# Router front without an all-reduce on GpSimd, expert weights gathered beside the rows, and one more tile finished by halves

**Profile.** How to read it: one execution, slowest core, us unless ns; L and a number is a source line. 1 busy time by engine, 2 the same in 40 slices (tenths; PEclk the granted TensorE clock), 3 DMA queues, 4 the chain that set the end, 5 groups by cost and what they waited for, 6 DMA issues and landing times.

```text
span 487.5 us, 13260 instructions
## 1 busy us (share of the span) xinstructions
PE 438.4 (90%) x4330; PEld 393.0 (81%) x4330; DVE 312.7 (64%) x553; ACT 290.2 (60%) x607; POOL 295.8 (61%) x450
## 2 busy tenths in 40 slices
PE   6805969999999999999999999999999999999970
PEld 5504858898888888898898888888899899998860
DVE  3899753775676756657756756645556667775540
ACT  5706803767877778678678674545455555554530
POOL 5410175167777777777767777766666576565351
PEclk8955589999999999999999999999999999999996
DMA  8919416263363453332243431332232332002221
GB/s 285 393 39 364 168 45 227 85 156 55 116 155 66 110 152 67 113 49 41 45 64 120 64 57 24 55 66 46 38 52 46 52 47 46 24 24 46 26 33 19
DMA packets 18778, 44.85 MB, mean 92 GB/s; under 512 B 3963, under 2 KB 13245, under 8 KB 16541
## 3 DMA queue, kind: packets, MB, share of 16 engines
q0 software_dynamic: 13632, 17.71, 21.6%
q1 hardware_dynamic: 5008, 26.26, 14.8%
q10 hardware_dynamic: 77, 0.04, 0.0%
HBM read 35.60 MB, written 13.50 MB: 101 GB/s over the span
## 4 chain that ended last, share of the span: by engine, by line
PE 43%; POOL 19%; issue 14%; ACT 8%; DVE 7%; DMA 5%; POOLq 2%; DVEq 1%; SPq 0%; ACTq 0%
PE bank L1170 29%; PE bank L1204 7%; POOL out L575 6%; ACT area L721 3%; POOL area L554 2%; POOL bound L499 2%; DMA out<-area,cto 2%; DVE area L970 2%; ACT area L707 2%; ACT w_hi L675 2%; PE bank L1053 2%; ACT area L731 1%; PE bank L1126 1%; PE bank L1146 1%; DVE area L968 1%
## 5 line engine op out<-in xcount | busy, mean ns | idle before, releaser
L1170 PE MATMUL bank<-area,w_hi 128*128 128x256 f16 x1536 | 253.7, 273 | 3.4 <-DVE area L970 2.3
L1170 PE MATMUL bank<-area,w_lo 128*128 128x256 f16 x768 | 209.4, 273 | 0.0
L721 ACT ACTIVATE area<-bank,cprm 128x256 f32<-128x256 f32 (+1 forms) x264 | 132.4, 555 | 73.0 <-PE bank L1170 64.9
L1170 PEld LDWEIGHTS bank<-area,w_hi 128*128 x1536 | 149.7, 98 | 22.1 <-issue 4.9
L968 DVE CAST area<-area 128x512 f16<-128x512 f32 (+1 forms) x144 | 65.3, 453 | 131.2 <-ACT area L721 119.9
L575 POOL DMA_INDIRECT out<-area,cto x71 | 118.6, 1671 | 44.9 <-issue 26.3
L970 DVE TENSOR_TENSOR area<-area 128x512 f16<-128x512 f32 (+1 forms) x144 | 98.9, 687 | 5.0
L554 POOL DMA_INDIRECT area<-in_x,cfrom x65 | 69.5, 1070 | 38.5 <-POOL cfrom L549 27.9
L1204 PE MATMUL bank<-w_hi,area 128*128 x512 | 89.1, 273 | 1.0 <-DVE area L970 1.0
L1170 PEld LDWEIGHTS bank<-area,w_lo 128*128 x768 | 75.1, 98 | 8.7
L731 ACT ACTIVATE area<-area,cw 128x256 f32<-128x256 f32 x71 | 32.2, 499 | 74.2 <-DVE area L975 57.0
(11 more groups left out here) (203 smaller groups left out, 486.5 us busy)
## 6 DMA issues: line engine op xcount, KB each, us to landing
stage<-in_weights SPq DMA_DIRECT2D x10, 1024.0 KB, 6.9
area<-in_x SPq DMA_DIRECT2D x8, 512.0 KB, 8.2
out<-in_x SPq DMA_DIRECT2D x8, 512.0 KB, 13.7
w_lo<-in_weights SPq DMA_DIRECT2D x4, 1024.0 KB
w_hi<-in_weights SPq DMA_DIRECT2D x2, 1024.0 KB, 9.9
out<-area,cto POOLq DMA_INDIRECT x71
area<-in_x,cfrom POOLq DMA_INDIRECT x65
prm<-in_b SPq DMA_DIRECT2D x8, 128.0 KB, 11.3
```

The source lines that it names most:

```text
L721: ins = act.activation(to[:, m * T + u * wide:m * T + (u + 1) * wide], ps_h[layer][b][:, a * T + u * wide:a * T + (u + 1) * wide], ACT.Rel ...
L1170: ins = nc.tensor.matmul(banks[m // 2][:, (m % 2) * T + u * wide:(m % 2) * T + (u + 1) * wide], weight, xp[:, cols], start=(k == 0 and n = ...
```

**Old kernel.**

| what | value |
|---|---|
| median of 3 runs | 487.53 us (486.86 to 488.2) |
| the profiled execution's own time | 489.31 us |
| span of the profile | 487.5 us |
| mean granted TensorE clock | 0.95 of full speed |
| busy: TensorE matmul | 438.4 us (90%) |
| busy: VectorE | 312.7 us (64%) |
| busy: ScalarE | 290.2 us (60%) |
| busy: GpSimd | 295.8 us (61%) |

**Task.**

```python
var = jnp.mean(x * x, axis=-1, keepdims=True)
xn = rms_w * (x * jax.lax.rsqrt(var + EPS))
gate = xn @ wg_W + wg_b + (genre_embed @ gg_W + gg_b)
gate_w = jax.nn.softmax(gate, axis=-1)
topk_w, topk_i = jax.lax.top_k(gate_w, TOP_K)
cw = jnp.sum(jax.nn.one_hot(topk_i, E, dtype=x.dtype) * topk_w[..., None], axis=-2)
h1 = jax.nn.relu(jnp.einsum('bsh,ehm->bsem', x, W1) + b1)
h2 = jax.nn.relu(jnp.einsum('bsem,emn->bsen', h1, W2) + b2)
out_e = jnp.einsum('bsen,enh->bseh', h2, W3) + b3
x = x + jnp.einsum('bseh,bse->bsh', out_e, cw)
```

**Modification.**

- The largest square sum goes over the partitions by a diagonal matrix (ScalarE) and one fp32 matmul against ones, with a maximum on VectorE. The all-reduce on GpSimd is gone.
- The weight of each slot no longer goes through the one-hot matmuls. The softmax of all eight experts is written, 8 values a row, beside a copy of the input in DRAM (`x_ext`, 264 columns); a gather fetches row and weights together, and in each step GpSimd loads the expert's number and copies one column of the gathered rows (`copy_weights`) where it copied two columns of a table. Only the first 3 of 8 parts of the copy of the input into the output stay at the start; the other 5 are issued once the rows of tile 1 have landed.
- The one-hot tables are keyed by halves of 128 slots: the row table has 128 x 8 entries a batch instead of 256 x 8, the tile table 72 columns instead of 36, made for two batches at once, each with its own buffer; a batch is 8 matmuls of 72 columns instead of 16 of 108, with 4 idle matmuls behind it.
- Counts are summed over a row's positions before the matmul that counts per partition, and the chain of small instructions is put in another order.
- `parameters(0)` stands behind the first gather; the high and low parts of expert 1's weights are made in steps 0 to 2.
- Tile 34 (`LAST - 1`) is finished, weighed and added by halves, as the paired tiles are.

The core of the diff ("..." marks what is left out):

```diff
+    x_ext = nc.dram_tensor("x_ext", (N + 1, ROW), F32, kind="Internal").ap()
...
-LOWS_AT, SQUARES_AT, SUMS_AT, HIGHS_AT, PARAMETERS_AT = {0: 2, 1: 3}, {}, {}, {}, {0: 1}
+LOWS_AT, SQUARES_AT, SUMS_AT, HIGHS_AT, PARAMETERS_AT = {1: 2, 2: 3}, {}, {}, {0: 2, 1: 3}, {0: 1}
...
-            return i + pair(i)
+            return i + pair(i) + (1 if i > LAST - 1 else 0)
+
+        def by_halves(i):
+
+            return paired(i) or i == LAST - 1
...
             for n in range(OUT_PARTS):
-                rows = slice(n * N // OUT_PARTS, (n + 1) * N // OUT_PARTS)
-                sp.dma_start(out[rows, :], x[rows, :]).then_inc(s_out0, 16)
+                first, size = n * N // OUT_PARTS, N // OUT_PARTS
+                at_row = first + (1 if first >= N // 2 else 0)
+                sp.dma_start(x_ext[at_row:at_row + size, 0:H], x[first:first + size, :]).then_inc(s_ext, 16)
+            sp.dma_start(x_ext[N // 2:N // 2 + 1, 0:H], x[0:1, :]).then_inc(s_ext, 16)
+            sp.dma_start(x_ext[N // 2:N // 2 + 1, H:ROW], x[0:1, 0:E]).then_inc(s_ext, 16)
+
+            def copy_out(first, end):
+                for n in range(first, end):
+                    rows = slice(n * N // OUT_PARTS, (n + 1) * N // OUT_PARTS)
+                    sp.dma_start(out[rows, :], x[rows, :]).then_inc(s_out0, 16)
+
+            copy_out(0, OUT_EARLY)
...
                     if q == PLACES:
                         sp.wait_ge(s_xg[1], SUB * 16)
+                        copy_out(OUT_EARLY, OUT_PARTS)
...
             pool.tensor_tensor(rs.unsqueeze(2), four[:, :, 0:1], four[:, :, 1:2], ALU.add).then_inc(s_sums, 1)
             pool.wait_ge(s_rs, 1)
-            link(pool.tensor_scalar(wt[:, 0:J], rs, WSCALE, None, ALU.mult))
-            link(pool.tensor_tensor(wt[:, J:2 * J], ex[:, E * J:], wt[:, 0:J], ALU.mult))
-            link(pool.tensor_copy(values[:, 1, :], wt))
-            pool.tensor_tensor(values[:, 2, :], wt, values[:, 1, :], ALU.subtract).then_inc(s_wt, 1)
-            pool.wait_ge(s_norm, 1)
-            link(pool.partition_all_reduce(xmax_all, xmax, P, RED.max))
+            pool.tensor_tensor(je(dense), je(ex), over_e(rs), ALU.mult).then_inc(s_dense, 1)
+            pool.wait_ge(s_peak, 1)
             pool.tensor_scalar(xmax4, xmax_all, 4.0, None, ALU.mult)
             link(power_of_two(sx, xexpo, xmax_all))
             link(inverse(inv_sx, xexpo))
             pool.memset(prm[:, :, 3:4], 0.0).then_inc(s_sx, 1)
-            pool.wait_ge(s_whole, 1)
-            pool.wait_ge(s_order, 1)
-            link(parameters(0))
...
-                        out=xg[:, s, u, :], out_offset=None, in_=x,
+                        out=xg[:, s, u, :], out_offset=None, in_=x_ext,
...
             def copy_parameters(i, s):
+                experts = []
                 for u in range(halves_of(i) if paired(i) else 1):
                     e = pool.value_load(etile[0:1, bass.ds(name_at(i, u), 1)], min_val=0, max_val=E - 1)
                     ins = pool.tensor_copy(parameters_of(i, s, u), prm[:, :, :].rearrange("p e c -> p (e c)")
                                            [:, bass.ds(e * PRM, PRM)])
+                    experts.append(e)
                 ins.then_inc(s_prm, 1)
+                return experts
+
+            def copy_weights(i, s, experts):
+                pool.wait_ge(s_xg[s], gathered(i) * 16)
+                for u, e in enumerate(experts):
+                    label = pool.value_load(order[0:1, bass.ds(e, 1)], min_val=0, max_val=E - 1)
+                    us = slice(u, u + 1) if paired(i) else slice(0, SUB)
+                    ins = pool.tensor_copy(cw[:, s, us].unsqueeze(2), xg[:, s, us, bass.ds(label + H, 1)])
+                ins.then_inc(s_cw, 1)
...
-                    copy_parameters(i + 2, s2)
-                if not paired(i):
+                    experts = copy_parameters(i + 2, s2)
+                if not by_halves(i):
                     pool.wait_ge(s_y, 2 * i + 3)
                     pool.sem_inc(s_own, 1)
-                if not first:
+                if first:
+                    pool.wait_ge(s_out0, OUT_PARTS * 16)
+                else:
                     pool.wait_ge(s_add, i * SUB * 16)
                     pool.sem_inc(s_own, 1)
                 if next2:
-
-                    copy_columns(cw[:, s2, :], tab_w, i + 2, s_cw)
+                    copy_weights(i + 2, s2, experts)
                 add_rows(i, s)
...
+            pool.wait_ge(s_ext, (OUT_PARTS + 4) * 16)
             pool.wait_ge(s_from, 1)
+            experts_of = []
             for i in range(RING):
                 gather(i, i, tab_from[:, i * SUB:(i + 1) * SUB])
                 if i == 0:
+                    pool.wait_ge(s_whole, 1)
+                    pool.wait_ge(s_order, 1)
+                    link(parameters(0))
                     pool.wait_ge(s_names, 1)
                 if i < 2:
-                    copy_parameters(i, i)
+                    experts_of.append(copy_parameters(i, i))
+            for i in range(2):
+                copy_weights(i, i, experts_of[i])
             pool.wait_ge(s_tab, 1)
-            for i in range(2):
-                copy_columns(cw[:, i, :], tab_w, i, s_cw)
-            pool.wait_ge(s_out0, OUT_PARTS * 16)
             for i in range(TILES):
...
+            act.wait_ge(s_norm, 1)
+            act.activation(peaks, ident[:, :], ACT.Copy, scale=xmax).then_inc(s_diag, 1)
             act.wait_ge(s_diff, 1)
             act.activation(ex, cand_ex, ACT.Exp).then_inc(s_exp, 1)
-            for q in range(2 * FRONT):
-                squares(q)
-            for e in range(FRONT):
-                weight_scales(e)
-                high_parts(2 * e)
-                high_parts(2 * e + 1)
+            act.wait_ge(s_dense, 1)
+            for h in range(2):
+                first = h * (N // 2 + 1)
+                act.dma_start(x_ext[first:first + N // 2, H:ROW].rearrange("(p j) e -> p j e", j=J),
+                              je(dense)[h * P // 2:(h + 1) * P // 2]).then_inc(s_ext, 16)
+            squares(0)
+            squares(1)
+            weight_scales(0)
+            high_parts(0)
+            high_parts(1)
+            squares(2)
+            squares(3)
...
-            dve.tensor_tensor(sel16, oh1, oh2, ALU.add).then_inc(s_sel, 1)
-            dve.tensor_tensor(je(cand_ex[:, 0:E * J]), je(gate), over_e(m1), ALU.subtract)
-            dve.tensor_tensor(cand_ex[:, E * J:], m2, m1, ALU.subtract).then_inc(s_diff, 1)
-            bias_sums()
-            dve.wait_ge(s_ssq, J)
-            dve.tensor_reduce(xmax, ssq[:, :], AX.X, ALU.max).then_inc(s_norm, 1)
-
+            link(dve.tensor_tensor(rows(sel16), ej(oh1), ej(oh2), ALU.add))
+            with nc.allow_low_precision(reason="counts up to J are whole numbers"):
+                dve.tensor_reduce(rowtot, rows(sel16), AX.X, ALU.add).then_inc(s_sel, 1)
+            dve.tensor_tensor_scan(running, restart[:, :], sel16, 0.0, ALU.mult, ALU.add)
             dve.wait_ge(s_cnt, 1)
...
-            for b in range(2 * J // BATCH):
+            for b in range(BATCHES):
                 ns = slice(b * BATCH, (b + 1) * BATCH)
-                if b >= 2:
-                    dve.wait_ge(s_inv, b - 1)
-                dve.tensor_tensor(hot_r[:, b % 2], iota_r, row16[:, ns].unsqueeze(1).to_broadcast([P, T, BATCH]),
-                                  ALU.is_equal)
-                link(dve.tensor_tensor(hot_c[:, b % 2], iota_c[:, :, :].unsqueeze(1).to_broadcast([P, RUNS, TILES, RUN]),
-                                       tile16[:, ns].rearrange("p (g n) -> p g n", n=RUN).unsqueeze(2)
-                                       .to_broadcast([P, RUNS, TILES, RUN]), ALU.is_equal))
-                if b == 0:
-                    dve.wait_ge(s_wt, 1)
-                for g in range(RUNS):
-                    gs = slice(b * BATCH + g * RUN, b * BATCH + (g + 1) * RUN)
-                    ins = dve.tensor_tensor(hot_q[:, b % 2, g],
-                                            hot_c[:, b % 2, g].unsqueeze(1).to_broadcast([P, 3, TILES, RUN]),
-                                            values[:, :, gs].unsqueeze(2).to_broadcast([P, 3, TILES, RUN]), ALU.mult)
+                span = slice(b * BATCH, b * BATCH + SPAN)
+                hot_s = hot_c[:, b * BATCH // SPAN]
+                if b % 2 == 0:
+                    n_hot = mark(dve.tensor_tensor(
+                        hot_s, iota_c[:, :, :].unsqueeze(1).to_broadcast([P, RUNS, COLS, RUN]),
+                        half16[:, span].rearrange("p (g n) -> p g n", n=RUN).unsqueeze(2)
+                        .to_broadcast([P, RUNS, COLS, RUN]), ALU.is_equal))
+                ins = dve.tensor_tensor(hot_r[:, b], iota_r, row16[:, ns].unsqueeze(1).to_broadcast([P, P, BATCH]),
+                                        ALU.is_equal)
+                if b % 2 == 0:
+                    need(n_hot)
```

(126 more changed lines are left out.)

148 lines of the change are left out of this document (65 added, 83 removed).

**Predicted.** TensorE was taken to run the tiles nearly without a gap from about 79 to 464 us. 487.5 - 15.5 (front) - 1.3 (tail) + 6 (GpSimd's steps) = 476.7 us; predicted 476.5, between 470 and 483 us.

**After the run.** Run time stayed within half a per cent, down by 0.49%.

| | before | after |
|---|---|---|
| median | 487.36 us (17 runs) | 485.0 us (17 runs) |
| lowest and highest | 484.95 to 490.47 us | 481.83 to 490.37 us |
| the profiled execution's own time, and its span | 489.31, 487.5 us | 486.11, 484.4 us |
| mean granted TensorE clock | 0.95 | 0.953 |

The ratio is 0.9951 (95% interval 0.9927 to 0.9974): faster by 2.4 us, a fifth of the 11 us that were forecast. Two of the 17 runs of the kernel after, 489.41 and 490.37 us, count as slow and are left out of the ratio.

What follows compares the result with a forecast made beforehand.

Steps and rivals of the forecast that it cites:

- the front: Up to the first gather: without the all-reduce and with shorter VectorE work, the gather leaves 15.5 us earlier.
- the tail: End of the kernel: finishing tile 34 by halves starts the first of the last adds sooner, 1.3 us gained.
- a table of rows to fetch: In the front: ready at 49.5 us instead of 60.5, with the gather right behind if the DMAs have landed.
- the eight batches of one-hot tables: VectorE's work in the front: with row tables halved, 18.2 us should become about 10.5.
- the reordered chain ahead of the batches: Small instructions in the front, ahead of the batches: the new order saves about 2 us.
- The 4096 pieces of 32 bytes with the weights: Slower case, with GpSimd losses: they take over 20 us, holding the first gather at 60 us; 491 us; slower 0.04.
- The price in GpSimd's steps: Register load in the weights' copy: some 2 us in each of six three-tile rounds, half stalling TensorE: 6 us lost.

**Why the prediction was wrong in size.**

It said 476.5 us (470 to 483), from 15.5 us gained in the front, 1.3 in the tail and 6 lost in GpSimd's longer steps. The kernel took 485.0 us, 2.4 us less than before instead of 11. The direction was right, the size and the range were not.

The main cause: the first tile started 15.1 us earlier, but the second tile's rows came late, which took 5.7 us, and TensorE's waits in tiles 5 to 10, with the clock that fell behind one of them, took 7.6 us. "Lead" below is how much earlier than in the kernel before the same mark of a tile comes (the start of ScalarE's copy of its turned rows).

**The front: right in sum.** Forecast was a table of rows to fetch at 49.5 us and the first gather right behind it, 15.5 us earlier. The table came at 48.3 us and the gather at 49.4 instead of 65.5 us, 16.0 us earlier; the eight batches of one-hot tables took 10.3 us (35.4 to 45.7) where 10.5 were forecast. That the sum fits so well is in part luck: the reordered chain ahead of the batches saved 4.1 us (39.5 to 35.4) where 2 were forecast, and behind them VectorE waited 2.6 us for TensorE's last products, which is more than the forecast left room for (some 1.5 us from the last batch to the table). The 4096 pieces of 32 bytes with the weights held nothing up.

**From the first gather to a running pipeline: the step that failed.** The forecast took the lead of the first gather for the lead of all tiles. The change also moved the parameters of expert 0 behind the first gather, and there they stand ahead of the gather of tile 1. GpSimd issued that one at 60.2 us, TensorE waited 4.3 us for its rows, with layer 2 of tile 0 behind them, and then ran at half clock until about 70 us. Of 15.1 us of lead 9.4 were left at tile 2, and the forecast had no such term. With the parameters put back ahead of the first gather, and nothing else changed, the kernel took 480.7 us, 4.3 us less, with a lead of 14.3 us at tile 2: of the single edits tried this one gave the most back. It costs a first gather some 2 us later.

Part of the 7.4 us between the gathers of tiles 0 and 1 looks like contention. The same instructions of `parameters(0)` took 4.1 us before (60.8 to 64.9) and 5.9 after (52.8 to 58.7), the two longest of them 1.02 and 1.24 us instead of 0.19, while VectorE made low parts of weights (1.28 us each). That agrees with the Trainium skill, "SBUF — State Buffer", section "SBUF: two separate sides": of a VectorE instruction with two inputs in SBUF, as these have, and a GpSimd instruction that reads SBUF, the first to start holds the pair of ports that they share until it ends.

The half clock after a pause is in the rows: 0.50 granted in 65 to 69 us after TensorE had stood from 60.5 to 64.9, and 24 filler matmuls took 2.7 us there where they had taken 1.5 at 55.8 us. It agrees with the Trainium skill, "TensorE: Matmul & The Clock Gate", section "The HAM clock gate": the array gets 1.2 or 2.4 GHz by how busy it has been of late. But the kernel before paid such a stretch as well, at tile 0 (0.50 granted in 70 to 72 us, 24 filler matmuls in 2.65 us), so the larger part of the 5.7 us is the new wait (4.3 us, where the kernel before idled 1.1 us ahead of layer 2 of tile 0).

**The price in GpSimd's steps: right in kind, wrong in place, and not alone.** Forecast were 2 us in each of six rounds of three tiles, half of it felt, 6 us. The lead fell by 7.6 us between tiles 5 and 10, and by only 0.9 us from there to tile 34. Without the register load, the weight taken from a fixed column, the kernel took 481.7 us, 3.3 us less, and the lead fell by 2.4 us in that stretch. So the load is a main part of this loss; the path from the copied parameters to the first add was 0.74 us shorter in that step (1.78 to 1.04 us). TensorE's waits in tiles 5 to 10 fell from 6.2 to 3.1 us; the other 2 us of the lead come from the clock, which stayed at 1.00 behind the wait for the rows of tile 7, though that wait was still 2.17 us.

**A term that the forecast did not have: gathers that meet a chunk of weights.** A 1 MB chunk was issued at 130.0 us and the gather for tile 7 was out by 133.0; its rows landed 4.2 us later instead of about 1.5, TensorE waited 2.4 us and ran most of the next layer 3 at half clock (4.3 instead of 2.6 us). Not all of the 4.2 us is the chunk: 60 of the gather's 64 packets had ended after 2.6 us, and the last four started as a 16 KB packet of the instruction queue ended (135.1 to 136.0 us). In the kernel before such a meeting took place as well (4.1 us for the rows of tile 7), but TensorE came for them at 142.9 us, 0.4 us after they had landed. With the later chunks held back until the rows of their step had landed, the kernel took 482.7 us, 2.4 us less, and the lead at tile 10 was 5.4 us instead of 1.8. The Trainium skill, "DMA: Bandwidth & Descriptors", section "Queues, rings and completion order", says that a DMA engine takes turns, packet by packet, between the queues that have work for it. Against the chunk the records of tile 7 show no such turns: the gather was out by 133.0 us, but its first packet starts at 134.5, behind the chunk's last at 134.1, and in the kernel before the gather had none between 139 and 141 us while the chunk had 77. At tile 6 the two do overlap at the end (gather packets from 119.9 us, the chunk's last start at 121.0). By these records a small gather waits for most of the large transfer that it meets; where in its way it is held was not tried.

The late issue and the slow landing are not separate terms: the lead lost in tiles 5 to 10 shrank by 5.2 us without the register load and by 3.5 us without the meetings, 8.7 us in sum where there were 7.6. They share the wait for the rows of tile 10 (1.42 us, 0.59 without the load, none with the chunks held). The wait for the rows of tile 7 went only with the chunks held, and there the clock fell one tile earlier, behind a wait of 2.19 us for VectorE. No run took both away at once. The loss of the start is separate in the main: with the parameters put back first, the fixed column gave 476.0 us and the held chunks 477.8, 9.0 and 7.2 us below the kernel after, where the single gains sum to 7.6 and 6.7. The leads at tile 10 of these two single traces, 10.0 and 8.9 us, are less than the sums of the single gains (12.9 and 11.7), so some overlap is not excluded.

**A rival that fell.** The low parts of expert 1's weights, made one step later since the change, could have set off the loss in tiles 5 to 10, as they hold back the weighing of tile 2. Put back to their old steps they brought no gain (485.2 us): TensorE's wait of 1.55 us at tile 5 fell to 0.30, but one of 2.06 us came at tile 4.

**The tail: right, a little larger.** Forecast 1.3 us. From tile 34 on, both kernels have the same work for TensorE, and the lead there is 0.9 us; the last add starts at 476.13 instead of 478.86 us, 2.7 us earlier, so the tail gave 1.8. It was read from the two traces; no run undid it alone.

**The sum, by the trace:** 15.1 at tile 0, less 5.7, less 7.6, less 0.9 in the tiles behind, plus 1.8 to the last add, make 2.7 us, in one execution of each kernel; the medians differ by 2.4.

**The range.** 470 to 483 us covered an error in the size of the price, not a missing term. What stays open: why GpSimd keeps up from tile 10 on with the same register load in every step, how much margin it has there, and what decides whether a wait of 2.2 to 2.7 us lowers the clock.

**What to carry to other kernels.**

When a front is shortened, follow the second item too: the pipeline runs when its second tile has its input, and what is moved behind the first gather may only have moved ahead of the next one. A gain at the start reaches the end only through stages that have slack; here TensorE moved up by 9.4 us and fell back onto the one engine that issued its gathers. And a pause of TensorE can cost more than its length, as the clock may fall with it: two edits here gained part of their lead only because it did not.

**What the runs showed of the hardware.**

- In the kernel after, waits of 4.3 and 2.4 us were each followed by work at TensorE's 1.2 GHz level, for 5 and for 3.5 us; the second made a layer 3 of 2.6 us take 4.3.
- The length of the wait alone does not tell: behind the rows of tile 7 the clock fell after waits of 2.36, 2.21 (low parts made early) and 2.68 us (parameters first and fixed column), and stayed at 1.00 after 2.43 (parameters first) and 2.17 us (fixed column).
- A gather of twice 128 rows lands 1.4 to 1.6 us after its issue, with rows of 1,024 as of 1,056 bytes, and, when a 1 MB load is in flight, after 3.2 to 4.6 us (tiles 4, 6, 7 and 10 of the kernel after); most of the load's packets go first.
- The last two to four of a gather's 64 packets can land 1.2 to 1.8 us behind the others: for tile 7, in the kernel after and in all six variants of it, they start as a 16 KB packet of the instruction queue ends, or up to 0.8 us later. That this packet holds them up is read from the times alone.
- A tiny GpSimd instruction of 0.2 us took 1.0 to 1.2 us where it met VectorE's work on weights, so a chain of fourteen such instructions is not a fixed 4 us (4.1 and 5.9 us here).
- 4096 writes of 32 bytes, issued from ScalarE's queue at 27.2 us, have their packets between 29.2 and 33.8 us, 15 us ahead of the first gather, and held nothing up.
